# A two-layer graph kernel: transposed input from DRAM instead of TensorE transposes, and a layer norm split into a mean and a late scale

**Profiler page.** The page is one execution under the profiler, slowest core; times in us unless marked ns, Lnnn a source line. Parts: engine busy times, 40 slices in busy tenths (PEclk is TensorE's granted clock), DMA queues, the critical chain, the costliest instruction groups (busy, mean ns, idle before and its releaser), DMA issues.

```text
span 513.5 us, 11307 instructions
## 1 busy us (share of the span) xinstructions
PE 493.6 (96%) x3368; PEld 455.6 (89%) x3368; DVE 420.3 (82%) x1382; ACT 369.1 (72%) x972; POOL 280.2 (55%) x496
## 2 busy tenths in 40 slices
PE   5879999999999999999999999999999999999975
PEld 5668999999999999999999999999999999999974
DVE  4588898888889888888988888898888888988753
ACT  2758777777877777787777778777777787777653
POOL 2366555656655565665556566555656655565541
PEclk8899999999999999999999999999999999999998
DMA  8101121110111111011111101111110111110001
GB/s 243 44 1 43 62 63 58 44 60 22 61 61 61 61 41 61 21 61 61 61 61 41 61 21 61 61 61 61 41 61 21 61 61 61 61 41 22 21 22 41
DMA packets 27915, 27.40 MB, mean 53 GB/s; under 512 B 1920, under 2 KB 27264, under 8 KB 27904
## 3 DMA queue, kind: packets, MB, share of 16 engines
q1 hardware_dynamic: 27904, 27.27, 16.3%
HBM read 18.88 MB, written 8.39 MB: 53 GB/s over the span
## 4 chain that ended last, share of the span: by engine, by line
PE 91%; ACT 3%; DVE 3%; DMA 1%; issue 1%; POOL 1%; SPq 0%; POOLq 0%; DVEq 0%
PE bank L591 83%; PE bank L683 5%; PE bank L646 3%; DMA WabT_raw<-WabT 1%; DVE z L580 1%; ACT gT_hi L336 0%; ACT W2g L311 0%; ACT squares L401 0%; DVE W2c L426 0%; DVE uT_lo L435 0%; DVE Wab_lo L420 0%; ACT uT_hi L340 0%; DVE h_lo L435 0%; ACT beta_bc L312 0%; ACT Wab_hi L303 0%
## 5 line engine op out<-in xcount | busy, mean ns | idle before, releaser
L361 ACT ACTIVATE g<-g 128x512 f32<-128x512 f32 x64 | 40.6, 634 | 68.7 <-DVE g L446 68.7
L591 PE MATMUL bank<-W_hi,gT_hi 128*128 128x256 f32 x256 | 72.8, 284 | 2.3 <-DVE A_lo L453 1.4
L591 PE MATMUL bank<-W_hi,gT_lo 128*128 128x256 f32 x256 | 72.5, 283 | 0.0
L591 PE MATMUL bank<-W_lo,gT_hi 128*128 128x256 f32 x256 | 72.4, 283 | 0.0
L253 POOL TENSOR_TENSOR ve<-mv,eps_ln 128x2 f32<-128x2 f32 x32 | 6.2, 195 | 105.3 <-DVE mv L510 105.3
L446 DVE SCALAR_TENSOR_TENSOR g<-bank,Dn,b_bc 128x512 f32<-128x512 f32 x64 | 48.0, 751 | 17.7 <-PE bank L591 17.0
L591 PE MATMUL bank<-Wab_hi,hT_hi 128*128 128x512 f32 x128 | 53.6, 419 | 3.8 <-DVE hT_lo L459 3.8
L591 PE MATMUL bank<-W_hi,uT_hi 128*128 128x512 f32 x128 | 50.6, 395 | 2.5 <-DVE uT_lo L435 2.5
L591 PEld LDWEIGHTS bank<-W_hi,gT_hi 128*128 128x128 f32 x256 | 48.3, 189 | 4.1 <-DVE A_lo L453 1.6
L435 DVE TENSOR_TENSOR uT_lo<-bank,uT_hi 128x512 fp32r<-128x512 f32 x32 | 22.1, 691 | 36.2 <-ACT uT_hi L340 36.2
L248 POOL TENSOR_TENSOR q_lo<-q,q_hi 128x256 fp32r<-128x256 f32 x64 | 45.9, 739 | 10.0 <-ACT q_hi L354 10.0
(11 more groups left out here) (112 smaller groups left out, 1795.5 us busy)
## 6 DMA issues: line engine op xcount, KB each, us to landing
x_s<-x SPq DMA_DIRECT2D x32, 256.0 KB, 2.7
adjT_s<-adjT SPq DMA_DIRECT2D x32, 256.0 KB, 3.0
out<-y SPq DMA_DIRECT2D x32, 256.0 KB, 2.2
WabT_raw<-WabT SPq DMA_DIRECT2D x1, 512.0 KB, 6.0
W1T_raw<-W1T SPq DMA_DIRECT2D x1, 512.0 KB, 7.3
W2T_raw<-W2T SPq DMA_DIRECT2D x1, 512.0 KB, 8.2
b_bc<-b SPq DMA_DIRECT2D x1, 256.0 KB, 5.6
b_bc<-b SPq DMA_DIRECT2D x2, 128.0 KB, 6.2
```

What stands on the lines that cost most here:

```text
L361: act.activation(g[:, c, :], g[:, c, :], ACT.Relu, accum_out=gsum[:, c:c + 1]).then_inc(g_ready, 1)
L591: i = pe.matmul(out_[:, 0:rhs.shape[-1]], lhsT, rhs, start=n == 0, stop=n == len(pairs) - 1)
```

**Timings so far.**

| what | before |
|---|---|
| median of 3 runs | 514.68 us (511.07 to 514.92) |
| profiled execution, span | 513.5 us |
| mean granted TensorE clock | 0.988 |
| PE busy | 493.6 us (96%) |
| DVE busy | 420.3 us (82%) |
| ACT busy | 369.1 us (72%) |
| POOL busy | 280.2 us (55%) |
| DMA read, written | 18.88 MB, 8.39 MB |
| chain that ended last | PE 91%, ACT 3%, DVE 3%, DMA 1% |

**Task.**

```python
h = relu(layernorm(x))                        # over the features, no scale, no bias
deg = sum(adj, axis=-1)
agg = (adj @ h) / max(deg, 1e-6)
x1 = x + relu(concat([h, agg]) @ W.T)         # W: 256 x 512, its halves give Q and V below
h2 = relu(layernorm(x1))
H = adj != 0;  w = adj's first row;  Dn = 1 / (H @ w);  Be = 1 / sum(H over nodes)
conv(z, W, b) = Dn * (H @ (Be * (H.T @ (z @ W.T)))) + b
g = relu(conv(h2, W1, b1))                    # hidden size 512
y = conv(layernorm(g) * gamma + beta, W2, b2)
out = x1 + h2 + y
```

**Modification.** The host passes x a second time, transposed (xT), and the kernel loads both. The mean of each node, which lies on partitions, is stored as a row of 256 values to DRAM and read back broadcast over all 128 partitions; for graph 0 alone, two TensorE transposes of the broadcast mean make that row. VectorE subtracts it from xT (zT); hT_hi and hT_lo are made from zT, not yet divided by the standard deviation. The factor rstd, which is positive, is applied where V and Q leave PSUM. The two DMAs of the mean are issued by the same queue as the loads and stores.

```diff
@@ sync, step
                     if first.exists:
+                        sp.wait_ge(zT_ready, first.count(1))
                         sp.wait_ge(x1_ready, first.count(1))
                     sp.dma_start(x_s[far.slot][:, :, :], x_v[far.index()]).then_inc(x_loaded[far.slot], 16)
+                    sp.dma_start(xT_s[far.slot][:, :, :], xT_v[far.index()]).then_inc(xT_loaded[far.slot], 16)
...
                     sp.dma_start(out_v[done.index()], y[done.slot][:, :, :]).then_inc(y_stored[done.slot], 16)
+                if far.exists and b.off > -3:
+                    sp.wait_ge(mv1_ready, far.count(1))
+                    sp.dma_start(mean_rows[far.slot].rearrange("(c p) -> p c", p=P),
+                                 mv1[:, :, 0], allow_slow_non_contiguous=True).then_inc(mean_stored[far.slot], 16)
+                    sp.wait_ge(mean_stored[far.slot], far.spread_count())
+                    sp.dma_start(mean_bc[far.slot][:, :],
+                                 mean_rows[far.slot].partition_broadcast(P)).then_inc(mean_spread[far.slot], 16)
@@ gpsimd, step
-                    pool.tensor_tensor(nm1[:, :], mv1[:, :, 0], neg_one[:, :], ALU.mult).then_inc(ve1_ready, 1)
...
+                    if first.exists:
+                        pool.wait_ge(V_lo_ready, first.count(NC))
+                    pool.tensor_tensor(rstd1[far.slot][:, :], ve1[:, :], neg_half[:, :], ALU.pow).then_inc(rstd1_ready, 1)
@@ scalar, copy_QV and step
-                    act.activation(V_hi[:, c, 0:F], ps_QV[c][:, F:2 * F], ACT.Copy)
-                    act.activation(Q1[:, c, :], ps_QV[c][:, 0:F], ACT.Copy).then_inc(QV_copied, 1)
+                    act.activation(V_hi[:, c, 0:F], ps_QV[c][:, F:2 * F], ACT.Copy,
+                                   scale=rstd1[ahead.slot][:, c:c + 1])
+                    act.activation(Q1[:, c, :], ps_QV[c][:, 0:F], ACT.Copy,
+                                   scale=rstd1[ahead.slot][:, c:c + 1]).then_inc(QV_copied, 1)
...
-                if ahead.exists:
-                    act.wait_ge(T_ready, ahead.count(1))
-                    act.activation(hT_hi[:, :, :], ps_T, ACT.Relu).then_inc(hT_hi_ready, 1)
                 if done.exists:
                     for c in range(NC):
                         act.wait_ge(qf_ready, done.count(NC, c + 1))
                         act.activation(q_hi[:, c, :], q[:, c, :], ACT.Copy).then_inc(q_hi_ready, 1)
                 elif b.exists:
                     w2_hi()
+                if ahead.exists:
+                    act.wait_ge(zT_ready, ahead.count(1))
+                    act.activation(hT_hi[:, :, :], zT[:, :, :], ACT.Relu).then_inc(hT_hi_ready, 1)
@@ vector, step
+                def low_V(c):
+                    dve.wait_ge(QV_copied, ahead.count(NC, c + 1))
+                    dve.scalar_tensor_tensor(out=V_lo[:, c, :], in0=ps_QV[c][:, F:2 * F],
+                                             scalar=rstd1[ahead.slot][:, c:c + 1], in1=V_hi[:, c, 0:F].bitcast(F32),
+                                             op0=ALU.mult, op1=ALU.subtract).then_inc(V_lo_ready, 1)
...
+                def centre_xT():
+                    dve.wait_ge(xT_loaded[ahead.slot], ahead.dma_count())
+                    if b.off == -2:
+                        dve.wait_ge(mean1_ready, 1)
+                        means = ps_mean1
+                    else:
+                        dve.wait_ge(mean_spread[ahead.slot], ahead.spread_count())
+                        means = mean_bc[ahead.slot][:, :]
+                    dve.tensor_tensor(zT[:, :, :], xT_s[ahead.slot][:, :, :],
+                                      means.unsqueeze(1).to_broadcast([P, NC, N]),
+                                      ALU.subtract).then_inc(zT_ready, 1)
...
                     i.then_inc(agg_ready, 1)
+                if ahead.exists:
+                    if first.exists:
+                        dve.wait_ge(hT_lo_ready, first.count(1))
+                    centre_xT()
...
-                if far.exists:
-                    dve.wait_ge(rstd1_ready, far.count(1))
-                    if ahead.exists:
-                        dve.wait_ge(T_ready, ahead.count(1))
-                    for c in range(NC):
-                        i = dve.tensor_scalar(z1[:, c, :], x_s[far.slot][:, c, :], nm1[:, c:c + 1],
-                                              rstd1[:, c:c + 1], ALU.add, ALU.mult)
-                    i.then_inc(z1_ready, 1)
@@ tensor, step
-                if ahead.exists:
-                    pe.wait_ge(z1_ready, ahead.count(1))
-                    for f in range(NC):
-                        for c in range(NC):
-                            i = pe.transpose(ps_T[:, f, part(c)], z1[:, c, part(f)], ident[:, :])
-                    i.then_inc(T_ready, 1)
+                if b.off == -2:
+                    pe.wait_ge(mv1_ready, 1)
+                    for c in range(NC):
+                        i = pe.transpose(ps_mean1[:, part(c)], mv1[:, c, 0:1].to_broadcast([P, P]), ident[:, :])
+                    i.then_inc(mean1_ready, 1)
```

More of the change, by code:

```diff
@@ L38, in dma_count, with spread_count, gnn_two_layers_kernel @@
         return self.round * 16 + 16 * (self.off // 2 + 1)
-def gnn_two_layers_kernel(nc, x, adjT, WabT, W1T, b1, gamma, beta, W2T, b2, out):
+    def spread_count(self):
+        return self.round * 16 + 16 * ((self.off + 1) // 2)
+def gnn_two_layers_kernel(nc, x, xT, adjT, WabT, W1T, b1, gamma, beta, W2T, b2, out):
     B, N, F = x.shape
@@ L61, in gnn_two_layers_kernel @@
     x_v = x.rearrange("b (c p) f -> b p c f", p=P)
+    xT_v = xT.rearrange("b (c p) n -> b p c n", p=P)
     adjT_v = adjT.rearrange("b (c p) n -> b p c n", p=P)
     out_v = out.rearrange("b (c p) f -> b p c f", p=P)
+    mean_rows = [nc.dram_tensor(f"mean_rows{i}", [N], F32, kind="Internal").ap() for i in range(2)]
     with ExitStack() as ctx:
@@ L96, in gnn_two_layers_kernel @@
         stats1, mv1 = sb("stats1", [P, NC, 6]), sb("mv1", [P, NC, 2])
-        ve1, nm1, rstd1 = sb("ve1", [P, NC]), sb("nm1", [P, NC]), sb("rstd1", [P, NC])
-        z1 = sb("z1", [P, NC, F])
+        ve1 = sb("ve1", [P, NC])
+        rstd1 = [sb(f"rstd1_{i}", [P, NC]) for i in range(2)]
+        xT_s = [sb(f"xT_s{i}", [P, NC, N]) for i in range(2)]
+        mean_bc = [sb(f"mean_bc{i}", [P, N]) for i in range(2)]
+        zT = sb("zT", [P, NC, N])
         hT_hi, hT_lo = sb("hT_hi", [P, NC, N], F32R), sb("hT_lo", [P, NC, N], F32R)
@@ L131, in chunks @@
             return t[:, :].rearrange("p (c n) -> p c n", c=NC)
-        ps_uT, ps_T, ps_y = chunks(bank[0]), chunks(bank[3]), chunks(bank[5])
+        ps_uT, ps_y = chunks(bank[0]), chunks(bank[5])
+        ps_mean1 = bank[3][:, 0:N]
         ps_R = [bank[1], bank[2]]
@@ L144, in gnn_two_layers_kernel @@
         x_loaded = [sem(f"x_loaded{i}") for i in range(2)]
+        xT_loaded = [sem(f"xT_loaded{i}") for i in range(2)]
+        mean_stored = [sem(f"mean_stored{i}") for i in range(2)]
+        mean_spread = [sem(f"mean_spread{i}") for i in range(2)]
         adj_loaded = [sem(f"adj_loaded{i}") for i in range(2)]
@@ L148, in gnn_two_layers_kernel @@
                  "wab_hi_ready wab_ready w1_hi_ready w1_ready w2_scaled w2_sums_ready w2_centred w2_hi_ready w2_ready "
-                 "T_ready QV_ready R_ready A_ready uT_ready w1out_ready gT_ready q_ready y_ready "
+                 "mean1_ready QV_ready R_ready A_ready uT_ready w1out_ready gT_ready q_ready y_ready "
                  "adj_hi_ready QV_copied uT_hi_ready B_hi_ready g_ready hT_hi_ready gT_hi_ready A_hi_ready "
@@ L154, in gnn_two_layers_kernel @@
                  "stats2_ready mv2_ready hT_lo_ready A_lo_ready Drec_ready Dn_ready h2_hi_ready qf_ready "
-                 "adj_lo_ready w_lo_ready ve1_ready rstd1_ready z1_ready ve3_ready rstd3_ready ve2_ready rstd2_ready "
+                 "adj_lo_ready w_lo_ready ve1_ready rstd1_ready zT_ready ve3_ready rstd3_ready ve2_ready rstd2_ready "
                  "norm2_ready x1b_ready h2_lo_ready q_lo_ready ypart_ready").split()
@@ L159, in gnn_two_layers_kernel @@
          wab_hi_ready, wab_ready, w1_hi_ready, w1_ready, w2_scaled, w2_sums_ready, w2_centred, w2_hi_ready, w2_ready,
-         T_ready, QV_ready, R_ready, A_ready, uT_ready, w1out_ready, gT_ready, q_ready, y_ready,
+         mean1_ready, QV_ready, R_ready, A_ready, uT_ready, w1out_ready, gT_ready, q_ready, y_ready,
          adj_hi_ready, QV_copied, uT_hi_ready, B_hi_ready, g_ready, hT_hi_ready, gT_hi_ready, A_hi_ready,
@@ L165, in gnn_two_layers_kernel @@
          stats2_ready, mv2_ready, hT_lo_ready, A_lo_ready, Drec_ready, Dn_ready, h2_hi_ready, qf_ready,
-         adj_lo_ready, w_lo_ready, ve1_ready, rstd1_ready, z1_ready, ve3_ready, rstd3_ready, ve2_ready, rstd2_ready,
+         adj_lo_ready, w_lo_ready, ve1_ready, rstd1_ready, zT_ready, ve3_ready, rstd3_ready, ve2_ready, rstd2_ready,
          norm2_ready, x1b_ready, h2_lo_ready, q_lo_ready, ypart_ready) = (s[n] for n in names)
@@ L267, in step @@
```

(38 more changed lines are left out.)

**Effect.** New time over old: 1.464, so slower.

The changed kernel takes 752.8 us (median of 4 runs, 751.55 to 754.29) against 514.8 us before. The ratio is 1.464, with a 95% interval of 1.461 to 1.468: slower by 238 us.

A forecast was written before the change was run, and what follows sets the result against it. The prediction took TensorE, gapless in the loop, as the bound, with VectorE right behind. Against 514.8 us before, a loop gain of 0 to 3 us and a start longer by 3 to 5 us gave 517 us, range 510 to 532.

The forecast's parts named there:

- The price of a trip: Mean's store and read: 2.2 us each like the output store, about 5 us with hand-overs, wanted after 5.65 us.
- The warning: In the loop, if each way of the mean takes 3 us, every step waits 0.6 us or more: about 535 us.
- What TensorE gives back: In the loop, removed input transposes free 13 us, but hT_lo moves 0.2 to 0.3 us later: 0 to 3 us gained.
- The start: Before the loop: one more 256 KB load, zT and hT_hi in series, W1 and W2 issued later: 3 to 5 us.
- The queue: Before the loop, it waits for the second graph's mean before issuing W1 and W2, which are used at 21.16 us.

**Why the prediction was wrong.**

The main cause of the slowdown is the store of the mean to DRAM in pieces of 4 B. It takes 7.7 us until it counts as complete, its packets move within the first 2 us of that, and the read that waits for it takes 4.7 us more. Both stand in a ring that nearly every step has to go round: one graph's mean, its store and read, zT, the rest of the step, the next graph's mean. With only that store changed, to one row of 1 KB instead of 256 values (the row holds zeros, so the mean is left out), the kernel took 513.96 us in one run beside 513.83 us for the kernel before; with the means made by TensorE transposes and no DMA it took 512.56 us, a ratio of 0.997 (0.995 to 0.999).

The prediction was 517 us, with a range of 510 to 532, and 752.8 us was measured. Point by point:

- **The price of a trip: the step that failed.** The prediction saw that the mean must go to DRAM and back within 5.65 us and set each trip at "the 2.2 us of the output store", about 5 us in all, so that "it just arrives". Measured were 7.7 and 4.7 us, with the hand-overs 12.6 us in the step shown, so that VectorE waited 6.2 us ahead of zT in each of 31 steps, 192.1 us in all. The row it borrowed from moves 256 KB in rows of 1 KB; it says nothing of 4 B pieces. That the whole changed kernel has 9,440 more packets under 512 B than before (11,360 against 1,920), 7,936 of them these 4 B pieces (31 stores of 256), was the size to look at, not the bytes.
- **The warning was the right mechanism, mis-sized.** It said that with trips of 3 us every step waits 0.6 us or more and the kernel takes about 535 us. The ring was there; its excess was about 7.5 us for each trip round (22.5 us on average against a step of 14.95 us), not 0.6. The 0.6 us itself doesn't come out of the prediction's own numbers: two trips of 3 us and the 0.6 us that its sum of 5 us leaves for hand-overs overrun 5.65 us by 0.95 us. The hand-overs measured 0.13 us in the step looked at.
- **What a wait costs was left out.** Behind about 5 us in which TensorE stood idle, the granted clock was 0.50 for at least 4.7 us in the step looked at, and the product y took 2.93 us instead of an estimated 1.4 us. The way from zT to the next mean took 10.55 us there, against 9.24 us in the run without the two DMAs, where TensorE had no such gap. VectorE's waits at zT add up to 192.1 us beside a loss of 238 us; how the rest divides between the slower stretches and the start was not measured.
- **What TensorE gives back: right in size by luck, wrong in reason.** The prediction said that of the 13 us of transposes only 0 to 3 us come back. Without the slow store, first output store to last took 449.1 us (store as one row) and 449.5 us (no DMA) instead of 452.5 us: 3.0 to 3.4 us. It named VectorE as the engine that holds TensorE, through hT_lo, which the QV product needs. In fact hT_lo ended 0.5 us before QV started, with zT in the middle of VectorE's step and no DMA to wait for. In the run with the single-row store, which has no transposes in the loop, TensorE is held by ScalarE: the product A for the first chunk needs B_lo, and uT_hi and B_lo are 1.4 us of ScalarE's work behind the u product. In the kernel before, the transposes had filled the time until then: B_lo ended at 258.44 us, and TensorE went on from the transposes to A at 258.63 us. With the single-row store the chain of waits goes through B_lo in each step of the loop, and the step was 14.84 us (303.74 to 318.58) against 14.95 us. In the run without the DMAs the transposes of the mean stand in that place, and the chain is all TensorE.
- **The start: too dear for itself, too cheap with the slow store.** The prediction added 3 to 5 us. With the single-row store the first output left at 60.4 us instead of 58.4 us, 2.0 us later; in the changed kernel at 85.0 us, 26.6 us later: its chain of waits goes there through the first store of the mean (10.4 us), behind which the queue issued W1 at 25.76 us instead of 3.28 us, and through two whole trips of the mean, 12.4 us each.
- **The queue.** That the queue stands still while it waits for the store, the prediction saw only for the start. In the loop it is a ring of its own: with both DMAs issued but no engine waiting for their landing, the kernel still took 590.67 us (ratio 1.150, 1.144 to 1.155), because the next x was loaded by the same queue behind that wait.

The Trainium skill, page "DMA: Bandwidth & Descriptors", section "Anatomy of one DMA — SWDGE (gpsimd) path", puts most of a DMA's fixed time, some 2 us, into the confirmation that the last byte has landed, and says of its wait for the write that it "can cause a surprisingly long delay especially when the write target is HBM". The trace agrees with the kind (5.8 us without a packet moving before the store of 4 B pieces counted as landed) and not with the size; this DMA goes by another path than the section's. By the Trainium skill's 2 us for each DMA the trip would have been an estimated 4 us, and would have fitted.

**What to carry to other kernels.**

Price a small DMA by its pieces and its completion, not by its bytes: look for the piece of memory that each packet writes, and if no row of the trace has that form, give the trip a wide bound. A value that goes to DRAM and back between two steps makes a ring; add up the whole ring, trip and work, and compare it with the step before trusting that the trip is hidden. A queue that waits for its own store holds every load behind it, so such a wait is better placed on a queue that nothing else needs; no run here tried that.

**What the runs showed of the hardware.**

- A store of 4 B pieces to DRAM was complete only after 7.7 us, with 128 pieces as with 256 (8.5 and 8.6 us in two other runs with 256); 128 pieces of 16 B took 1.4 us, and one row of 1 KB 1.12 us from its issue to that of the read that waits for it. The Trainium skill, page "DMA: Bandwidth & Descriptors", section "Specifications", puts all transfers below 512 B together, as read-modify-write. Here 4 B and 16 B, both below, differ by 6.3 us.
- The read of the freshly stored row, 128 KB in all, took 4.7 us behind the store of 4 B pieces (128 or 256 of them), 4.0 us behind that of 16 B and 2.9 us behind the single row; of other rows, behind the 4 B store, 3.6 us. Why the form of a completed store still slows the next read was not tried.
- Taking a wait away can show a second ring right behind it: 17.4 us through the queue, behind the 23.2 us through zT, each in the step looked at.
